# Earlier inverse sums, half-wise projections, a convolution split between two engines, and a shorter router in a decoder kernel

**Trace summary.** The page is one execution under the profiler, slowest core; times in us unless marked ns, Lnnn a source line. Parts: engine busy times, 40 slices in busy tenths (PEclk is TensorE's granted clock), DMA queues, the critical chain, the costliest instruction groups (busy, mean ns, idle before and its releaser), DMA issues.

```text
span 2633.4 us, 37625 instructions
## 1 busy us (share of the span) xinstructions
PE 2283.4 (87%) x14094; PEld 1290.3 (49%) x14138; DVE 1785.7 (68%) x2366; ACT 1730.1 (66%) x3437; POOL 1032.5 (39%) x577
## 2 busy tenths in 40 slices
PE   4887999989888798988988889898898878989889
PEld 2554545552455454655245545455425554545542
DVE  4577979654468697976346779796535677879743
ACT  2556959467455695946845579694584547778657
POOL 0001838533200293853410039394250004848515
PEclk9999999899999899999999989998999998989899
DMA  7000101003100010100400001010040001001013
GB/s 210 9 1 17 49 17 41 17 9 109 42 9 1 17 49 17 48 9 9 124 26 9 1 25 41 25 41 9 13 128 10 1 1 33 32 25 40 9 37 105
DMA packets 46226, 93.21 MB, mean 35 GB/s; under 512 B 9808, under 2 KB 27856, under 8 KB 46032
## 3 DMA queue, kind: packets, MB, share of 16 engines
q1 hardware_dynamic: 43856, 88.56, 11.1%
q10 hardware_dynamic: 2176, 2.10, 0.2%
HBM read 87.22 MB, written 3.41 MB: 34 GB/s over the span
## 4 chain that ended last, share of the span: by engine, by line
PE 55%; DVE 14%; issue 14%; ACT 9%; POOL 7%; DMA 0%; SPq 0%; POOLq 0%; DVEq 0%; ACTq 0%
PE ps L1544 17%; PE ps L1538 8%; POOL region L518 5%; PE ps L1357 4%; PE ps L1374 4%; PE ps L1270 4%; PE ps L1389 3%; PE ps L1257 2%; ACT region L607 2%; PE ps L1298 2%; DVE region L920 2%; DVE region L936 2%; PE ps L1576 1%; PE ps L1491 1%; DVE stats L868 1%
## 5 line engine op out<-in xcount | busy, mean ns | idle before, releaser
L1538 PEld LDWEIGHTS ps<-ident,region 128*128 128x128 f32 x1920 | 248.4, 146 | 278.5 <-issue 228.7
L709 ACT ACTIVATE region<-region,small 128x510 f32<-128x510 f32 x512 | 367.8, 718 | 16.0 <-DVE xT L1146 9.2
L462 POOL TENSOR_TENSOR rstd<-var_eps,minus_half 128x2 f32<-128x2 f32 x56 | 41.9, 748 | 801.0 <-DVE var_eps L879 699.8
L717 ACT ACTIVATE region<-region 128x512 f32<-128x512 f32 x480 | 338.1, 707 | 0.3
L1146 DVE TENSOR_TENSOR_SCAN region<-region,ps 128x512 f32<-128x512 f32 x256 | 312.3, 1220 | 21.1 <-ACT region L709 3.0
L1538 PE MATMUL ps<-ident,region 128*128 128x128 f32 x1920 | 297.3, 281 | 31.8 <-ACT region L717 31.8
L504 POOL TENSOR_TENSOR region<-region 128x1024 f32<-128x1024 f32 x128 | 302.9, 2367 | 47.0 <-DVE region L1146 46.7
L607 ACT ACTIVATE region<-ps,region 128x256 f32<-128x256 f32 (+1 forms) x512 | 221.8, 445 | 139.2 <-DVE region L920 122.2
L1374 PE MATMUL ps<-ident,region 128*128 128x128 f32 x1408 | 206.2, 292 | 72.3 <-ACT region L591 26.2
L1544 PE MATMUL ps<-region,ident 128*128 128x512 f32 x512 | 263.9, 603 | 0.0
L518 POOL TENSOR_TENSOR region<-region 128x512 f32<-128x512 f32 x120 | 152.0, 1275 | 240.3 <-DVE region L1200 240.3
(11 more groups left out here) (238 smaller groups left out, 4300.3 us busy)
## 6 DMA issues: line engine op xcount, KB each, us to landing
region<-c_dram SPq DMA_DIRECT2D x64, 512.0 KB, 3.7
region<-gates_dram SPq DMA_DIRECT2D x256, 128.0 KB, 2.8
ctx_in<-in_ctx SPq DMA_DIRECT2D x8, 256.0 KB, 3.3
x_in<-in_x SPq DMA_DIRECT2D x8, 256.0 KB, 3.0
w_in<-in_inT SPq DMA_DIRECT2D x2, 1024.0 KB, 10.1
mask_in<-in_mask SPq DMA_DIRECT2D x8, 256.0 KB, 3.0
side<-in_side SPq DMA_DIRECT2D x8, 256.0 KB, 2.9
out<-x ACTq DMA_DIRECT2D x8, 256.0 KB, 2.3
```

The costliest lines, as they stand in the source:

```text
L709: actv.activation(dA[:, p % 2, :].rearrange("p (g t) -> p g t", g=PAIR)[:, :, 1:], delta[:, m, :].rearrange("p (g t) -> p g t", g=PAIR)[:, ...
L717: actv.activation(buT[n % 2][:, tt, :], duT[:, tt, :], ACT.Copy, scale=bT[:, tt, n:n + 1])\
L1538: ins = pe.transpose(ps[:, BU_BANK + q % 4, of(0, tt)], buT[n % 2][:, tt, m * P:(m + 1) * P], ident[:])
```

**Old kernel.**

| what | value |
|---|---|
| median of 3 runs (lowest to highest) | 2636.32 us (2635.33 to 2639.29) |
| the profiled execution's own time | 2635.27 us |
| its span in the profile | 2633.4 us |
| TensorE matmul / weight load busy | 87% / 49% |
| VectorE, ScalarE, GpSimd busy | 68%, 66%, 39% |
| mean granted TensorE clock | 0.951 |
| chain that ended last | TensorE 55%, VectorE 14%, issue 14%, ScalarE 9%, GpSimd 7% |

**Computes.**

```python
def softmax_attention(q, k, v, w_o):          # three blocks, 16 heads of 16 features
    att = softmax(mask(scale * q @ k.T))
    return (att @ v).reshape(B, S, 256) @ w_o.T

def conv_mlp(x):                              # bit_linear: rows rounded to 8 bits, weights to -1, 0, 1
    h = bit_linear(x, w1)                     # 256 -> 1024
    h = depthwise_conv1d(h, conv_w, conv_b)   # three taps along the sequence
    return bit_linear(silu(h), w2)            # 1024 -> 256

def mamba_stack(x):                           # two selective-scan blocks, then a weighted norm
    h = x
    for i in range(2):
        h = h + mamba_block(rmsnorm(h, norm_w[i]), ...)
    return rmsnorm(h, norm_f_w)

def experts(x):                               # 8 heads of 32 features per row, 16 experts, 2 chosen
    t = (x @ Wm + bm).reshape(-1, 32)
    topw, topi = top_k(softmax(t @ expert_emb), 2)
    eo = gelu(t @ W1 + b1) @ W2 + b2          # of every expert
    return (take(eo, topi) * topw).sum(1).reshape(B, S, 256) @ Wo + bo
```

**Change tried.** Attention turns the last inverse sums before the last product of probabilities and values, and copies the inverse sums (not the product) to SBUF ahead of the multiplication. A projection finishes its first two row tiles before the last two. In the MLP three of the eight tiles (1, 4, 6) have their convolution on TensorE, as three matmuls with diagonal weights that ScalarE writes; two tiles are scaled out of PSUM per tile convolved on VectorE; row tiles are turned one step earlier, and the last rounded tile is copied by two engines. The router chooses on logits instead of softmax values, and divides at the end. The down matmuls of the experts begin a piece earlier and catch up in smaller steps. The final two norms are one function.

```diff
-DOWN_LAG, GATES_AT = 7, 5
-HMIDS = DOWN_LAG + 1
+DOWN_LAG, GATES_AT = 6, 3
+HMIDS = 8
+ON_PE = (1, 4, 6)
+ACT_ORDER = (1, 0, 2, 4, 3, 6, 5, 7)
@@ ScalarE, attention @@
-                    actv.wait_ge(sem["pv_done"], PAIRS * (n + 1))
-                    actv.activation(oT_sb, ps[:, 6:8, :], ACT.Copy).then_inc(sem["oT_ready"], 1)
+                    if n < 2:
+                        for k in range(KD):
+                            actv.wait_ge(sem["flip_ps"], KD * [2, 4][n] + k + 1)
+                            actv.activation(inverse_sb[:, k, :], ps[:, 2 + k, :], ACT.Copy).then_inc(sem["inverse_sb"], 1)
@@ ScalarE, MLP @@
+                    for j, m in enumerate(ON_PE):
+                        for k in range(3):
+                            ins = actv.activation(taps3[:, 3 * j + k, :], ident[:], ACT.Copy, scale=conv3_w[:, m, k:k + 1])
+                    ins.then_inc(sem["taps3_ready"], 1)
...
+                            own = MH if t < TT else MH // 2
@@ VectorE, attention: the last inverse moves ahead of the last evacuation @@
+                            if g == GROUPS + 1:
+                                inverse(TT - 1)
                             if g >= 2:
                                 evacuate(g - 2)
...
                     for k in range(KD):
-                        dve.wait_ge(sem["oT_ready"], n + 1)
-                        dve.wait_ge(sem["flip_ps"], KD * [2, 4, 8][n] + k + 1)
-                        dve.tensor_tensor(xT[:, k, :], oT_sb[:, k, :], ps[:, 2 + k, :], ALU.mult).then_inc(sem["flip_sb"], 1)
+                        dve.wait_ge(sem["inverse_sb"], KD * n + k + 1)
+                        dve.wait_ge(sem["pv_done"], PAIRS * (n + 1))
+                        dve.tensor_tensor(xT[:, k, :], inverse_sb[:, k, :], ps[:, 6 + k, :], ALU.mult)\
+                            .then_inc(sem["flip_sb"], 1)
@@ VectorE, final norms @@
-                norm(6, h_res, rms=True, add=(3, h_res), weight=norm_f[:])
-                dve.wait_ge(sem["xn_ready"], 4 * 7)
-                in_order(dve.tensor_tensor(x[:], x[:], xn[:], ALU.add))
-                norm(7, x)
+                final_norms()
@@ VectorE, the new function's core @@
+                        mark(dve.tensor_tensor(xn[:, two, :], h_res[:, two, :],
+                                               norm_f[:].unsqueeze(1).to_broadcast([P, 2, D]), ALU.mult))
...
+                            dve.scalar_tensor_tensor(out=x[:, t, :], in0=xn[:, t, :], scalar=rstd[:, t:t + 1], in1=x[:, t, :],
+                                                     op0=ALU.mult, op1=ALU.add).then_inc(sem["xn_ready"], 1)
@@ VectorE, router @@
-                    in_order(dve.tensor_tensor(pr, pr, over(z_sum), ALU.mult))
...
-                    choose(pr, first)
...
-                    choose(left, lg)
+                    in_order(dve.scalar_tensor_tensor(out=pick, in0=lg, scalar=0.0, in1=ranks, op0=ALU.is_equal, op1=ALU.mult))
+                    lowest_index(first)
...
+                    in_order(dve.tensor_tensor(first, first, over(z_sum), ALU.mult))
@@ TensorE, project_tokens @@
-                    for k in range(tiles - 1):
+                    whole = tiles - 1 if r == 5 else tiles - 2
+                    for k in range(whole):
...
+                    for p in range(2):
+                        for k in range(whole, tiles):
+                            pe.wait_ge(sem[ready[0]], ready[1] + k)
+                            for tt in (2 * p, 2 * p + 1):
+                                ins = piece(tt, k)
+                        ins.then_inc(sem["res_ps"], 1)
@@ TensorE, attention @@
+                    flip([2, 4, 8][n], xn, "inverse_ready", TT * n + 1, bank=2)
                     values(PAIRS - 1)
-                    flip([2, 4, 8][n], xn, "inverse_ready", TT * n + 1, bank=2)
@@ TensorE, MLP @@
-                    keep_busy(24, 5)
+                        pe.matmul(o, taps3[:, 3 * j + 1, :], u, start=True, stop=False)
+                        pe.matmul(o[:, :, 1:], taps3[:, 3 * j, :], u[:, :, :-1], start=False, stop=False)
+                        pe.matmul(o[:, :, :-1], taps3[:, 3 * j + 2, :], u[:, :, 1:], start=False, stop=True)\
+                            .then_inc(sem["conv3_ps"], 1)
...
+                    conv3(1)
+                    keep_busy(4, 5)
+                    conv3(2)
+                    keep_busy(8, 5)
...
                     for tt in range(TT + 1):
+                        if tt + 2 < TT:
+                            pe.wait_ge(sem["rounded_ready"], tt + 1)
+                            turn_act(tt + 2)
                         if tt < TT:
                             turn_back(tt)
...
-                        if tt + 2 < TT:
-                            turn_act(tt + 2)
@@ TensorE, experts @@
-                            keep_busy(8, DOWN_BANK)
+                        if GATES_AT <= v < DOWN_LAG:
+                            keep_busy(3, DOWN_BANK)
                         if v == DOWN_LAG:
-                            keep_busy(8, DOWN_BANK)
                             pe.wait_ge(sem["gatesT_sb"], 1)
-                        due = min(v - 1, 2 * (v - DOWN_LAG) + 2) if v >= DOWN_LAG else 0
+                        due = min(v - 1, 3 * (v - DOWN_LAG) // 2 + 2) if v >= DOWN_LAG else 0
```

More of the change, by code:

```diff
@@ L78 @@
     max_ready probs_ready probsT_ps probsT_sb pv_done
-    inverse_ready oT_ready res_ps   (attention; res_ps: what is added to the residual rows)
-    q8_ready q8T_ps q8T_sb q_back_ready diag_ready back_ps back_sb up_ps up_sb conv_mid conv3_done act_ready actT_ps
-    scale2_ready rounded_ready q8hT_ps q8hT_sb down_ps down_added   (convolution MLP)
+    inverse_ready inverse_sb res_ps   (attention; res_ps: what is added to the residual rows)
+    q8_ready q8T_ps q8T_sb q_back_ready diag_ready back_ps back_sb up_ps up_sb taps3_ready conv_mid conv3_done conv3_ps act_ready actT_ps
+    scale2_ready rounded_ready q8hT_ps q8hT_sb q8hT_last down_ps down_added   (convolution MLP)
     in_ps in_sb gate_ready conv5_mid last_tap_ready last_tap_added conv5_done xs_ready xdbl_ps
@@ L218, in program @@
         probsT.append(h_res[:].rearrange("p (k t) d -> p k (t d)", k=2))
-        oT_sb = part([KD, TOK])
+        inverse_sb = part([KD, TOK])
         scaled = [part([4, S]) for _ in range(3)]
@@ L231, in program @@
         back_rows = part([TOK])
-        up = [part([TOK]) for _ in range(3)]
+        up = [part([TOK]) for _ in range(MH)]
         act = part([MH, TOK])
@@ L235, in program @@
         q8hT = [part([MH, P], BF16) for _ in range(2)]
+        taken[0] = max(taken[0], 14000)
+        taps3 = part([3 * len(ON_PE), P])
         taken[0] = 0
@@ L292, in program @@
         RES_BANK = (0, 0, 4, 4, 0, 0)
+        CONV3_BANKS = (6, 7, 4)
         def of(k, t):
@@ L632, in ffn, with middle @@
                         .then_inc(sem["back_sb"], 1)
[L633 to L640, removed]
-                                .then_inc(sem["act_ready"], 1)
+                    on_dve = [m for m in range(MH) if m not in ON_PE]
+                    def middle(m):
+                        actv.wait_ge(sem["up_sb"], m + 1)
+                        actv.activation(act[:, m, :], up[m], ACT.Identity, scale=conv3_w[:, m, 1:2],
+                                        bias=conv3_b[:, m:m + 1]).then_inc(sem["conv_mid"], 1)
+                    middle(on_dve[0])
+                    middle(on_dve[1])
+                    for m in ACT_ORDER:
+                        if m in ON_PE:
+                            j = ON_PE.index(m)
+                            actv.wait_ge(sem["conv3_ps"], j + 1)
+                            actv.activation(act[:, m, :], ps[:, CONV3_BANKS[j], :], ACT.Silu, bias=conv3_b[:, m:m + 1])\
+                                .then_inc(sem["act_ready"], 1)
+                        else:
+                            i = on_dve.index(m)
+                            actv.wait_ge(sem["conv3_done"], i + 1)
+                            actv.activation(act[:, m, :], act[:, m, :], ACT.Silu).then_inc(sem["act_ready"], 1)
+                            if i + 2 < len(on_dve):
+                                middle(on_dve[i + 2])
                     for t in range(TT + 1):
@@ L855, in in_order, with norm @@
                     dve.wait_ge(sem["dve_order"], order[0])
-                def norm(u, src, rms=False, dst=None, add=None, weight=None):
-                    dst = xn if dst is None else dst
+                def norm(u, src, rms=False, add=None):
+                    dst = xn
                     for p in range(2):
@@ L883, in norm @@
                             dve.wait_ge(sem["rstd_ready"], 2 * u + t // 2 + 1)
[L884 to L887, removed]
+                        if rms:
                             ins = dve.tensor_scalar(dst[:, t, :], src[:, t, :], rstd[:, t:t + 1], None, ALU.mult)
@@ L978, in attention @@
                             inverse(g // QUADS - 1)
-                    inverse(TT - 1)
+                    if n == 2:
```

(137 more changed lines are left out.)

15 lines of the change are left out of this document (2 added, 13 removed).

**Forecast.** Short serial chains between engines, not one engine's total, were taken as the bound: 2.9 + 4.5 + 5 + 3.5 = 15.9 us a turn, 64 us in four turns, giving 2572; predicted 2574 us, range 2555 to 2602.

**Effect.** Faster: a run takes 2.6% less time than it did.

The changed kernel takes 2564.77 us (median of 4 runs, 2560.36 to 2566.39) where the kernel before took 2635.82 us (4 runs, 2628.79 to 2639.29): a ratio of 0.9736, with a 95% interval of 0.972 to 0.9753. That is 71 us less, inside the stated range of 2555 to 2602 us.

What follows compares the result with a forecast made beforehand.

Steps and rivals of the forecast that it cites:

- The bound is serial chains between engines: Where the change acts, short serial chains between engines set the time; what is taken off one shortens each of four turns.
- The end of an attention: Copy of the product (1.02 us) between last product and projection: about 1.0 us off three attentions, 2.9 us a turn.
- Projections by halves: VectorE's first add behind a projection waits for two fewer pieces, 0.9 us; five projections a turn, 4.5 us.
- The MLP: Six of sixteen outer taps leave VectorE, saving 3 us; earlier turning and a halved last copy save 2 us; together 5 us.
- The experts: Two batches of eight filling matmuls shrink to nine single ones, gates come about 2 us earlier: 3.5 us.
- The fused norm: The norm made one function trades one add for two products: nothing gained.
- The strongest way to a slower kernel: Fewer filling matmuls lower TensorE's clock; MLP and ten expert pieces some 25 us a turn longer, about 2672 us; slower 0.04.

**Why the prediction was right in its time and partly wrong in its sum.**

The main cause: short serial chains between engines became shorter, by 13.7 us a turn, 55 us in all, read from turns whose stretches were not lengthened by the lower clock: 2.9 us at the ends of the attentions, 3.4 by projections in halves, 4.3 in the MLP, 2.8 in the experts, 0.3 in the final norms. The other 16 of the measured 71 us are put down to TensorE's granted clock, which the forecast did not count on: by the traces a turn lost 18.4 us, and the 4.7 us beyond the chains lie mostly in stretches where the kernel before was granted less in some or all of its turns, 1.8 on the way to attention 2's projection, 1.6 at the experts' start, the rest in the main in attention 1 and ahead of the first Mamba scan. That the forecast of 2574 us held is therefore in part luck, two misses that cancel: it had 64 us of moved work, 9 too many, and none of the clock.

- *The bound is serial chains between engines, not an engine's total.* Right. TensorE's busy time fell by 28.5 us, VectorE's by 13 and ScalarE's by 3, the span by 75: most of what went was waiting.
- *The end of an attention: 1.0 us at three places, 2.9 us a turn.* Right. From the last product to the projection it was 1.86 us and is 0.88. With the old ends alone put back the same 1.0 us came back at each, 3.0 us a turn.
- *Projections by halves: 0.9 us at five places, 4.5 us a turn.* The size is right (2.97 us to the first add before, 2.10 after), the number of places is the step that failed: it is four, 3.4 us. The forecast took it that nothing else runs beside these chains, but behind attention 0 TensorE makes keys and values anyway. Timeline of the changed kernel there (VectorE's last normalised rows, TensorE's last values, the turning of the rows):

```profile
737.27 0.74 DVE L911 TENSOR_SCALAR xn<-x,mean_var,rstd 128x256 f32<-128x256 f32 x2 [0.26 <-POOL rstd L467]
...
740.08 1.99 PE L1402 MATMUL ps<-w_v,ctxT 128*128 128x256 f32 x8
741.91 1.04 PE L1329 MATMUL ps<-ident,xn 128*128 128x128 f32 x8
```

  The rows are ready at 738.0 us, and TensorE comes for them at 741.9: nearly 4 us of slack, so an earlier norm is worth nothing there. With tile-by-tile projections put back alone three of the four stretches grew by 0.83 to 0.86 us, and the fourth by 2.47, the norm's 0.87 and 1.6 more at a clock of 0.91 instead of 0.97; behind attention 0 the query's first matmul came 13.3 us after the projection with and without the halves.
- *The MLP: 3 us in the convolution, where VectorE sets the pace, and 2 in the row tiles.* The second was 2.25. VectorE did set the pace (it was busy for 15.75 of the convolution's 17.2 us), but the first was mis-sized: 2.0 us. The last SiLU comes earlier by more, but then the fill (matmuls whose result nobody reads) is in the way. In the changed kernel eight filling matmuls hold TensorE until 827.4 us, and all 16 turns of activations queue behind them; VectorE's first maximum starts 1.6 us behind the end of the last SiLU (827.43 to 829.07). Before, the last SiLU and the last turns were these:

```profile
856.79 0.63 ACT L640 ACTIVATE region<-region 128x512 f32<-128x512 f32 x1 [0.86 <-DVE region L1020]
857.47 0.20 PEld L1447 LDWEIGHTS ps<-ident,region 128*128 128x128 f32 x2 [1.29 <-ACT region L640]
857.48 0.44 PE L1447 MATMUL ps<-ident,region 128*128 128x128 f32 x2 [1.06 <-ACT region L640]
```

  and the maximum started at 857.84, 0.4 us behind that SiLU's end. So about 1.2 us a turn were given back to the fill; a kernel without those eight was not tried. With the old MLP alone put back the time rose by 23 us, and in the shortest turns 4.3 us a turn of it lay in these two stretches.
- *The experts: 3.5 us.* Mis-sized: moved work gives 2.8 us. The gates come 2.24 us earlier, the first down matmul another 2.3 us (at equal clock), and 1.8 us are given back, as the down matmuls catch up in smaller steps and the last GELU comes later behind the first down matmul. The whole stretch got 4.4 us shorter, and not 2.8, because in every turn of the kernel before the second up matmul and its fill ran at the lower clock, 1.6 us. With the old router and order put back, the one turn without that showed 84.4 us from the logits to the last GELU, and the others 86.0; the changed kernel has 81.6.
- *The fused norm: nothing.* It gave 0.3 us: 9.8 us from the first add to the turning of the rows, 10.1 before.
- *The strongest way to a slower kernel: less fill, a lower clock, 25 us a turn.* The opposite came: the mean granted clock rose. Windows over the stretch from Mamba 1's projection to attention 2's, the four turns of the kernel before, then of the changed one (window and length; busy time of TensorE, its weight loads, VectorE, ScalarE and GpSimd; granted clock, DMA share, GB/s):

```profile
483.20:575.40 92.20, 77.02 (x597) 53.16 (x596) 56.68 (x80) 55.00 (x156) 41.62 (x22) 0.81 0.02 7
1137.00:1223.80 86.80, 70.04 (x597) 49.48 (x596) 56.63 (x80) 54.76 (x156) 41.61 (x22) 0.90 0.02 7
1783.80:1872.40 88.60, 71.03 (x597) 48.78 (x596) 56.59 (x80) 54.61 (x156) 41.64 (x22) 0.88 0.02 7
2434.10:2520.90 86.80, 70.03 (x598) 49.49 (x597) 56.63 (x80) 54.74 (x156) 41.63 (x22) 0.90 0.02 7
```

```profile
472.20:556.90 84.70, 69.96 (x598) 49.41 (x597) 57.79 (x83) 53.72 (x155) 42.39 (x22) 0.90 0.02 7
1103.70:1188.40 84.70, 69.97 (x598) 49.50 (x597) 57.82 (x83) 53.70 (x155) 42.37 (x22) 0.90 0.02 7
```

  Between turns at the same 0.90 the stretch lost 2.1 us, as moved work has it (0.87 halves, 0.98 attention's end, 0.3 norm). The mean lost 3.9 us, for two turns of before ran at 0.81 and 0.88. In the changed kernel all four turns are alike; two are shown.

Is this the change's doing or a matter of place? Two kernels with nothing undone, but with each turn made longer by filling matmuls of 1.7 or 4.3 us, lost 13 and 24 us, where their own work is 7 and 17. Each of four kernels with one part put back lost 2.2 to 5.6 us a turn beyond that part, most of it in stretches of unchanged code; by time they add up to 90 us, more than the whole gain. So where the lower clock fell moved with the length of a turn and with what stood in it, and the changed kernel happens to lie well. The Trainium skill, "TensorE: Matmul & The Clock Gate", Part 1, says that the chip's monitor of TensorE's activity runs freely and is not set back when a kernel starts; that agrees with the 74.5 and 77.6 us, at clocks of 0.93 and 0.89, that one stretch took in two turns of the run with 4.3 us more. The same page (Terms) prices the time at the lower level by the share of pulses left out; by it, as an estimate, the 48 us fewer at the lower level (258 before, 210 after) would be worth 24 us, above the 16 that are left. Low time cost nothing where another engine set the pace: the MLP's convolution of the kernel before took 17.19 us with the clock granted at 0.90, and 17.34 us at 0.98, where the low part fell on the last turning of activations (0.69 us instead of 0.44). What moves each single low stretch was not settled.

**What to carry to other kernels.**

Price a shorter chain at each place by what its consumer does meanwhile: four of five norms paid and the fifth was hidden by 4 us of other work on TensorE. Fill that keeps the clock up is work too, and what stands behind it on TensorE waits: sixteen more filling matmuls at a turn's end were free and came with a clock of 0.98 instead of 0.93 in the next stretch, eight behind the MLP's convolution held up what was needed next. And take parts out one at a time with the traces beside the times: put back one at a time, the four parts add up to 90 us by their times and to 54 us by the stretches where each acts, and only the latter is theirs.

**What the runs showed of the hardware.**

A delay of 1.7 us a turn on the path cost 3.25 us a turn, and sixteen more filling matmuls at a turn's end cost nothing that can be measured. Kernels of this study lost 6 to 22 us beyond their own change of work, mostly in stretches of unchanged code, and one and the same stretch was granted a clock of 0.89 to 0.98.
